# A graph network's pair stage: gathers issued in step with TensorE, later row stores, and no wait for TensorE's own products

### Which function is being tuned?

```python
h_proj = jnp.einsum('nd,rde->rne', h, relation_weight)   # 32 relations, made before this stage
t_r = h_proj[etype, src]                                 # rows of sources, one per edge
h_r = h_proj[etype, dst]                                 # rows of destinations, one per edge
att = jnp.sum(t_r * jnp.tanh(h_r + efeat), axis=-1)
...
msg = h[src] * a[:, None]
```

### What was edited?

Five things change, all in `relation_rows` and `Tiles`. POOL's loop is written out, without the copy of the indices to `stage`, and its four columns of a pair batch wait for `paired`, that is until TensorE has finished the batch two before. ACT's store of a full buffer moves from the end of its half turn to the third batch of the next. TensorE no longer waits for its own products and `hot_used` is gone: VectorE waits for the count of products instead, and `counted` begins at 7. `psP` takes four PSUM banks in place of two, and each half of a batch waits only for the same half of the batch two before. ACT's first turn stands outside the loop.

```diff
--- before.py
+++ after.py
@@ -567,14 +567,14 @@
         self.iota = s.ps("iota_w", [P, P, 2], bf16)
         self.ps = s.ps("psA", [P, self.RING, 512])
         self.rows_made, self.spread = s.sem("rows_made"), s.sem("iota_spread")
-        self.hot_made, self.hot_used = ([s.sem(f"{n}{k}") for k in range(2)] for n in ("hot_made", "hot_used"))
+        self.hot_made = [s.sem(f"hot_made{k}") for k in range(2)]
         self.stored = [s.sem(f"tile_stored{k}") for k in range(tiles)]
         self.counted, self.moved = s.sem("counted"), s.sem("moved")
 
     def one_hots(self, c, v, tile, k):
 
 
-        v.wait_ge(self.hot_used[k], tile + 1)
+        v.wait_ge(self.counted, tile * self.NG + (self.NG if k else self.FIRST))
         n, lo = self.UNITS[k].stop - self.UNITS[k].start, self.UNITS[k].start
         at = bass.ds(tile * TS + lo, n) if not isinstance(tile, int) else slice(tile * TS + lo, tile * TS + lo + n)
         c.link(v.tensor_copy(self.cols[:, k, :, 0:n, :], self.g.colsT[:, :, :, at].rearrange("p w e s -> p w s e")))
@@ -598,8 +598,7 @@
         for e in range(2):
             pe.transpose(self.iota[:, e * (P // 2):(e + 1) * (P // 2), :].rearrange("p w e -> p (w e)"), self.numbers[:, e, :],
                          self.unit[:, :]).then_inc(self.spread, 1)
-        for k in range(2):
-            pe.sem_inc(self.hot_used[k], 1)
+        pe.sem_inc(self.counted, self.NG)
 
     def products(self, pe, i, r, n):
 
@@ -613,9 +612,6 @@
                 last = pe.matmul(self.bank(r, n)[:, j * TC:(j + 1) * TC], self.hot[:, k, st, :, e],
                                  self.hot[:, k, self.WIDE + st, 0:TC, e], start=e == 0, stop=e == 1)
         last.then_inc(self.counted, 1)
-        if n in (self.FIRST - 1, NG - 1):
-            pe.wait_ge(self.counted, tile * NG + n + 1)
-            pe.sem_inc(self.hot_used[k], 1)
 
     def bank(self, r, n):
         return self.ps[:, (r * self.NG + n) % self.RING]
@@ -630,7 +626,7 @@
         tile, m = i * self.tiles + r, min(self.GS, TS - n * self.GS)
         if n == 0:
             act.wait_ge(self.stored[r], i * 16 + 16)
-        act.wait_ge(self.counted, tile * self.NG + n + 1)
+        act.wait_ge(self.counted, tile * self.NG + (self.NG + n + 1))
         act.activation(self.tile[:, r, :, n * self.GS * WD:(n * self.GS + m) * WD],
                        self.bank(r, n)[:, 0:m * TC].rearrange("p (s a) -> p a s", a=NB), ACT.Copy).then_inc(self.moved, 1)
 
@@ -656,19 +652,19 @@
     UNIT_AT = {0: (0, 1), 3: (1, 0), 5: (1, 1), 7: (2, 0), 10: (2, 1), 12: (3, 0)}
     parts_at = [[divmod(q, Tiles.NG) for q in range(TB * Tiles.NG * n // (2 * M), TB * Tiles.NG * (n + 1) // (2 * M))]
                 for n in range(2 * M)]
-    assert M * BP * NCH == NP and TB * (NCH // 2) == NT and TB * Tiles.NG % Tiles.RING == 0
+    assert K % M == 0 and M * BP * NCH == NP and TB * (NCH // 2) == NT and TB * Tiles.NG % Tiles.RING == 0
     with phase(nc) as s:
-        stage, rows = s.sb("stage_i", [P, 2, K], i32), s.sb("rows_s", [P, 2, K, 2 * D])
+        rows = s.sb("rows_s", [P, 2, K, 2 * D])
         locs, near = s.sb("pair_loc", [P, 2, PC * CE], u8), s.sb("near", [P, 2, W], bf16)
         hot, window = s.sb("pair_hot", [P, 2, W]), s.sb("window", [P, 2, BP, D])
         run, same = s.sb("pair_run", [P, 2, PC, D]), s.sb("same_c", [P, 2, PC])
         lane_i, lane = s.sb("lane_i", [P, 1], i32), s.sb("lane", [P, 1])
-        psP = s.ps("psP", [P, 2, BP * D])
+        psP = s.ps("psP", [P, 2, 2, 512])
+        pair_sum = lambda n, j: psP[:, n % 2, j // (BP // 2), j % (BP // 2) * D:(j % (BP // 2) + 1) * D]
         got = [s.pool_sem(g, k) for k in range(2)]
         two = lambda name: [s.sem(f"{name}{k}") for k in range(2)]
         locs_in, window_in, run_out, t_out, x_out = (two(n) for n in ("locs_in", "window_in", "run_out", "t_out", "x_out"))
-        dve_c, copied, staged, numbered, laned, told = (
-            s.sem(n) for n in ("dve_c", "copied", "staged", "numbered", "laned", "told"))
+        dve_c, numbered, laned, told = (s.sem(n) for n in ("dve_c", "numbered", "laned", "told"))
         paired, neared, hot_ready, chained = (s.sem(n) for n in ("paired", "neared", "hot_ready", "chained"))
         tiles = Tiles(nc, g, s, TB)
         batch = lambda i, n: i * (2 * M) + n
@@ -723,15 +719,16 @@
 
             @block.gpsimd
             def _(pool):
-                c = Chain(pool, copied)
                 pool.iota(lane_i[:, :], pattern=[[1, 1]], base=-1, channel_multiplier=-1).then_inc(numbered, 1)
-                with pool.Fori(0, NCH // 2) as i:
-                    c.begin(i, 2)
-                    for k in range(2):
-                        pool.wait_ge(t_out[k], i * 16 + 16)
-                        pool.wait_ge(x_out[k], i * 16 + 16)
-                        gather_columns(pool, g.hpx, 2 * D, g.hpST, stage, rows, c, i, k, got, staged)
-                c.end(NCH // 2)
+                for x in range(NCH):
+                    i, k = divmod(x, 2)
+                    pool.wait_ge(t_out[k], i * 16 + 16)
+                    pool.wait_ge(x_out[k], i * 16 + 16)
+                    for j in range(K):
+                        if j % (K // M) == 0:
+                            pool.wait_ge(paired, x * M + j // (K // M) + 1)
+                        pool.indirect_dma_start(rows[:, k, j, :], None, g.hpx,
+                                                bass.IndirectOffsetOnAxis(g.hpST[:, x * K + j:x * K + j + 1], 0)).then_inc(got[k], 16)
 
             @block.tensor
             def _(pe):
@@ -745,9 +742,10 @@
                             skip_runtime_bounds_check_because="bounded where the table is made")[1]
                         pe.wait_ge(window_in[n % 2], i * (16 * M) + (n // 2 + 1) * 16)
                         pe.wait_ge(hot_ready, batch(i, n) + 1)
-                        pe.wait_ge(chained, batch(i, n) * BP + 9)
                         for j in range(BP):
-                            last = pe.matmul(psP[:, n % 2, j * D:(j + 1) * D], hot[:, n % 2, j * CE:(j + 1) * CE],
+                            if j in (0, BP // 2):
+                                pe.wait_ge(chained, batch(i, n) * BP + (5 + j))
+                            last = pe.matmul(pair_sum(n, j), hot[:, n % 2, j * CE:(j + 1) * CE],
                                              window[:, n % 2, bass.ds(rel[j], 1), :].rearrange("p o c -> p (o c)"),
                                              start=True, stop=True)
                         last.then_inc(paired, 1)
@@ -771,7 +769,15 @@
                     act.wait_ge(neared, batch(i, n) + 1)
                     act.activation(hot[:, n % 2, :], near[:, n % 2, :], ACT.Relu, bias=1.0, scale=-1.0).then_inc(hot_ready, 1)
 
-                def turn(i, last):
+                def store_rows(i, k):
+                    x = i * 2 + k
+                    act.wait_ge(got[k], i * (16 * K) + 16 * K)
+                    act.dma_start(g.t_rows.rearrange("p (j c) -> p j c", c=D)[:, bass.ds(x * K, K), :],
+                                  rows[:, k, :, 0:D]).then_inc(t_out[k], 16)
+                    act.dma_start(g.x_src.rearrange("(j p) c -> p j c", p=P)[:, bass.ds(x * K, K), :],
+                                  rows[:, k, :, D:2 * D]).then_inc(x_out[k], 16)
+
+                def turn(i, first, last):
                     for n in range(2 * M):
                         k, m = divmod(n, M)
                         if n + 1 < 2 * M:
@@ -780,18 +786,17 @@
                             pair_hots(i + 1, 0)
                         for r, part in parts_at[n]:
                             tiles.move(act, i, r, part)
-                        if m == M - 1:
-                            x = i * 2 + k
-                            act.wait_ge(got[k], i * (16 * K) + 16 * K)
-                            act.dma_start(g.t_rows.rearrange("p (j c) -> p j c", c=D)[:, bass.ds(x * K, K), :],
-                                          rows[:, k, :, 0:D]).then_inc(t_out[k], 16)
-                            act.dma_start(g.x_src.rearrange("(j p) c -> p j c", p=P)[:, bass.ds(x * K, K), :],
-                                          rows[:, k, :, D:2 * D]).then_inc(x_out[k], 16)
+                        if m == 2 and k == 0 and not first:
+                            store_rows(i - 1, 1)
+                        if m == 2 and k == 1:
+                            store_rows(i, 0)
 
                 pair_hots(0, 0)
-                with act.Fori(0, LAST) as i:
-                    turn(i, False)
-                turn(LAST, True)
+                turn(0, True, False)
+                with act.Fori(1, LAST) as i:
+                    turn(i, False, False)
+                turn(LAST, False, True)
+                store_rows(LAST, 1)
                 for k in range(2):
                     act.wait_ge(t_out[k], (NCH // 2 + 1) * 16)
                     act.wait_ge(x_out[k], (NCH // 2 + 1) * 16)
@@ -818,7 +823,7 @@
                         at = m * BP + j
```

(2 more changed lines are left out.)

### What does the profiler show before the change?

One profiled execution on the slowest core, in us unless ns is written; L12 is line 12 of the kernel. 1 busy time (PEld: TensorE's weight loads), 2 busy tenths in 40 slices (PEclk: granted clock), 3 DMA queues, 4 the chain that ended last, 5 costly groups with the idle time before them and its releaser, 6 DMA issues. The chain is left out here.

```text
span 7172.5 us, 104019 instructions
## 1 busy us (share of the span) xinstructions
PE 4169.5 (58%) x26738; PEld 3399.1 (47%) x26809; DVE 4872.8 (68%) x7367; ACT 2366.3 (33%) x3637; POOL 3656.5 (51%) x4209
## 2 busy tenths in 40 slices
PE   5888888100039854666652555554497555554496
PEld 2788887100029854555551333333495332233495
DVE  4666667696831115767664998886676998886675
ACT  5455555112802214656651222221221212221220
POOL 3677667000120016777753777775361777774351
PEclk9555555555559876777776876667797877776795
DMA  8788888895538852433324777775563777775561
GB/s 324 221 251 245 239 250 243 231 244 222 223 57 296 282 182 102 144 112 143 112 106 62 194 200 201 201 201 149 112 145 91 197 201 200 201 201 153 109 143 49
DMA packets 1472936, 1297.84 MB, mean 181 GB/s; under 512 B 1258057, under 2 KB 1297631, under 8 KB 1459902
## 3 DMA queue, kind: packets, MB, share of 16 engines
q1 hardware_dynamic: 902078, 663.49, 30.5%
q0 software_dynamic: 168608, 443.33, 23.2%
q10 hardware_dynamic: 402144, 189.78, 9.6%
HBM read 943.87 MB, written 351.34 MB: 181 GB/s over the span
## 5 line engine op out<-in xcount | busy, mean ns | idle before, releaser
L2398 POOL DMA_INDIRECT rows_p<-node_rows,stage_i x1632 | 1545.2, 947 | 718.0 <-issue 706.1
L2452 PE MATMUL psZ<-parts_r,hot_t 128*128 x4896 | 1121.3, 401 | 820.0 <-DVE lz L2533 810.1
L2452 PEld LDWEIGHTS psZ<-parts_r,hot_t 128*128 128x128 bf16 x4896 | 595.5, 122 | 1351.7 <-issue 1017.4
L260 POOL DMA_INDIRECT rows_s<-hpx,stage_i x784 | 746.8, 953 | 270.8 <-issue 246.2
L260 POOL DMA_INDIRECT both<-table,stage_i x784 | 742.6, 947 | 263.8 <-issue 239.0
L750 PE MATMUL psP<-window,pair_hot 128*128 x3136 | 709.8, 420 | 138.6 <-DVE pair_run L820 91.4
L2541 DVE TENSOR_TENSOR psZ<-psZ,rows_p 128x1320 f32<-128x1320 f32 x408 | 625.6, 1533 | 206.4 <-DMA rows_p<-node_rows,stage_i 179.6
L750 PEld LDWEIGHTS psP<-window,pair_hot 128*128 128x128 f32 x3136 | 679.9, 328 | 172.1 <-issue 171.6
L2489 ACT ACTIVATE near<-locs,node_lane 128x1536 bf16<-128x1536 uint8 x136 | 214.2, 1575 | 1464.9 <-DMA locs<-loc_rows 1464.8
L820 DVE SCALAR_TENSOR_TENSOR pair_run<-pair_run,same_c,psP 128x64 f32<-128x64 f32 x1568 | 439.9, 281 | 326.4 <-PE psP L750 272.0
L2825 PE MATMUL ps_steps<-A,xs 128*65 128x125 f32 x5184 | 576.6, 271 | 138.8 <-DMA xs<-x_src 79.4
(11 more groups left out here) (534 smaller groups left out, 6882.5 us busy)
## 6 DMA issues: line engine op xcount, KB each, us to landing
tile<-adj SPq DMA_DIRECT2D x168, 781.2 KB, 4.7
xs<-x_src SPq DMA_DIRECT2D x432, 128.0 KB, 3.0
x_src<-rows_p SPq DMA_DIRECT2D x204, 256.0 KB, 4.0
hpx<-stage ACTq DMA_DIRECT2D x25, 2048.0 KB, 7.0
window<-hpx SPq DMA_DIRECT2D x196, 256.0 KB
dst_runs<-pair_run SPq DMA_DIRECT2D x28, 1792.0 KB, 7.2
eaT<-in_ea SPq DMA_DIRECT2D x28, 1792.0 KB, 6.9
adj<-tile SPq DMA_DIRECT2D x42, 781.2 KB, 8.5
```

The source lines that it names most:

```text
L260: pool.indirect_dma_start(buf[:, k, j, 0:width] if width == buf.shape[3] else buf[:, k, j, D:2 * D], None, table, bass.IndirectOffsetOnAxi ...
L2398: pool.indirect_dma_start(rows[:, k, j, :], None, g.node_rows, bass.IndirectOffsetOnAxis(stage[:, k, j:j + 1], 0)).then_inc(got[k], 16)
L2452: last = pe.matmul(psZ[:, n % 2, j, 0:ZH], hot[:, k, col * CE:(col + 1) * CE], parts[:, bass.ds(at[col], 1), q, :].rearrange("p o c -> p ( ...
```

### How fast was the old version?

| what | value |
|---|---|
| time, median of 3 runs | 7174.22 us |
| the profiled execution's own time | 7174.02 us |
| its span | 7172.5 us |
| mean granted TensorE clock of the span | 0.697 |
| TensorE busy, of the span | 4169.5 us (58%) |
| VectorE busy | 4872.8 us (68%) |
| ScalarE busy | 2366.3 us (33%) |
| GpSimd busy | 3656.5 us (51%) |
| pair batches of the changed stage, first to last `run` instruction | 205.1 to 1282.3 us |

### What was expected?

The prediction took the order of work on TensorE to bound the pair stage (1077 us). Taking 91.4 us of idle gives about 986, near GpSimd's floor; with 25 to 30 given back, net about 62: 7174 to 7112 us, range 7070 to 7160.

### Did it help?

About level: a run takes 0.18% more time than it did.

The kernel after the change takes 7178.48 us (median of 40 runs, 7154.22 to 7199.23), the kernel before 7169.44 us (median of 40, 7149.65 to 7178.89; the 7174.22 us further up were the median of 3). The ratio over all runs is 1.0018, with a 95% interval of 1.0012 to 1.0024: it got slower by 0.18%, 13 us in the mean and 9 us in the median. 7112 us was forecast, within 7070 to 7160. In the profiled execution (7174.91 us, span 7173.4 us) the pair stage, from the first sum in `run` to the last, took 1091.4 us (201.7 to 1293.1 us), and in the kernel before 1077.2 us (205.1 to 1282.3 us).

What follows compares the result with a forecast made beforehand.

Steps and rivals of the forecast that it cites:

- TensorE's wait for its own products: Pair stage: 91.4 us of idle in 85 pieces, read as this wait plus index loads behind it, which the change removes.
- Its store still holds it up once a half turn: ScalarE's row store in the pair stage: the 33.5 us of TensorE's waits for ScalarE's one-hots were to stay.
- The strongest way to the other side: Pair stage: tied gathers make 196 batches wait 0.6 us more, losing 118 us, time about 7200; slower by over 0.3%: 0.06.
- GpSimd's floor: Pair stage: GpSimd's 744 us busy plus 246 us of issue between gathers set a lower limit of 990 us.
- giving back 25 to 30 us: Pair stage: waits return with TensorE, GpSimd and VectorE's one-hots close together, costing 25 to 30 of the 91 us.
- The split of `psP`: Pair stage's PSUM banks, four in place of two: claimed to be worth little, some 5 us.
- The last store behind the loop: The last row store, now after the pair stage's loop, may add a few us.

### Why was the prediction wrong?

**The main cause of the measured outcome.** The change takes out a wait of TensorE that alone is worth 53 us (7124.53 against 7177.52 us), and it moves ScalarE's row store to a moment at which SyncE has just issued a 1.8 MB store of sums. There the issue of `x_src`, the second half of the row store, holds ScalarE for 9.0 us in place of 3.9 (medians; 8.7 to 9.9 us in 22 of 28 half turns, 5.7 to 6.5 in five). TensorE's wait for ScalarE's one-hots grows from 33.5 to 187.9 us, and the gain is gone. The move alone made the kernel before 115 us slower (7292.35 us). With the store alone put back the whole change took 7127.44 us, 50 us less than the kernel before beside it; with it two batches later, 7110.21 us, 67 us less; as it stands it takes 7178.48 against 7169.44. With the tie of the gathers left out the change took 7193.22 us and the issue 8.9 us, so the tie is not the cause. Moving SyncE's store three batches earlier shortened the issue to 4.04 us but not the time (7184.62 us), because TensorE then waited elsewhere, by inference for its window loads.

**TensorE's wait for its own products: right.** The prediction read 91.4 us of idle, which the profile puts down to VectorE's sums, as the wait for products that the change takes out. With that wait alone out, the row fell to 23.5 us, and in the whole change to 12.8. So TensorE's instruction stream had waited for its own products, as predicted. With that wait alone out, 67.9 us less on the row became 48.5 us less of stage; the wait for the one-hots grew by 44.1 us meanwhile.

**"Its store still holds it up once a half turn": the step that failed.** The prediction let the 33.5 us of waits for one-hots stay, as if the store cost ScalarE the same wherever it stood. The term was 33.5 us and measured 187.9. The prediction had the duration of the issue at the old place, where the nearest store of the sums is 16 to 20 us away, and used it for the new one. The code says where SyncE's store goes: in the fifth batch of a half turn SyncE waits for `paired`, which has come when TensorE has finished the third batch, and the moved row store follows ScalarE's last move of the third batch. Both thus hang on the same batch of TensorE. That the two stores would meet could be read before any run. What the meeting costs could not: the trace of the kernel before has no row store just behind a store of the sums.

**The strongest way to the other side: right place, wrong carrier.** It was to be more DMA traffic, with windows or rows late in every batch. The DMA share of the stage did not rise (0.83 to 0.82), no wait for windows shows in the change, and the delay came once a half turn for about 5 us more and not 196 times for 0.6. That its 118 us are close to the 115 us of the moved store alone is chance.

**GpSimd's floor and giving back 25 to 30 us: about right once the collision is gone.** Predicted was 986 us plus 25 to 30 for the stage, and 62 us less for the kernel; with the store two batches later the stage took 1008.1 us and the kernel 67 us less (7110.21 us). GpSimd, which waited 112.6 us for TensorE in the change, then waited 8.5; its 738.4 us busy and 266.7 us of issue fill 1005 of the 1008 us, where the prediction had put its floor at 990. The total agrees, but in part by luck: the waits for the one-hots were then 70.4 us and not the 33.5 that were to stay, and the row of TensorE's own products kept 30.8 us. The split of `psP` was put at 5 us; it was not tried by itself. Together with the tie and the written-out gathers it brought nothing measurable with the store at its old place.

**The last store behind the loop: small, as said.** The stage in which the rows are used began 10.9 us later, and the pair stage had ended 10.8 us later, so the store itself adds next to nothing.

**Pieces that do not add up.** Minus 53 and plus 115 make plus 62, and the change is at plus 9. Put the other way, with the store at its new place the rest of the change is worth 114 us (7292.35 against 7178.48), with the store at its old place 50. Two things differ in the run with the moved store alone: GpSimd waits 161.7 us for stores to land (36.5 before), and TensorE still waits 90.8 us in the row of its own products. The written-out, tied gathers have no such wait for stores (none in the change; 105.1 us where the tie was left out, at a ratio of 1.0015 against 1.0018). So this wait was not the limit in the change. Whether it was in the kernel with the moved store alone, and how the 53 us between plus 62 and plus 9 come about, stays open.

The Trainium skill, in DMA: Bandwidth & Descriptors, section Queues, rings and completion order, says that each DMA engine takes turns between the queues that have work for it; that agrees with ScalarE's store being slowed while SyncE's 1.8 MB are under way (`t_rows`, its first half, landed 14.2 us after its issue in the change, and 6.4 us after it where SyncE's store was issued three batches earlier; medians), though no run here shows the turns themselves. The same page, section Issuing engines are not separate DMA queues, calls the time that an issue takes on the sequencer "usually small relative to the DMA itself"; here the issue of `x_src` took 3.9 us of the 14.0 us to its landing before the change, and 8.9 of 16.2 us in the collision with the gathers untied (medians), on an engine that TensorE waits for, and the measurement decides.

### What carries over to other kernels?

A DMA issue is time of the engine that issues it, and that time depends on what else is on the DMA engines at that moment: before moving a large store, write down when every other queue issues its large transfers, on both sides of the move, and keep them apart by more than the time that one takes to land (7.1 us here; 9.4 us and more apart, the issue was short, and 2.8 to 3.2 us apart it was still 5.7 to 6.5 us; in between nothing was measured). The engine that the profile names for a wait is inferred: TensorE's idle time was put down to VectorE's sums in 85 pieces of 1.08 us, but the code has 84 waits of another kind, and the run with that wait alone taken out confirmed the second reading. And a change in several parts can hold a gain and a loss of the same size; only running the parts apart shows that 67 us were to be had.

### What did the runs show of the hardware?

The issue of an 896 KB store of 256-byte pieces right behind another of the same size on the same queue took 3.85 to 4.04 us (medians of five kernels in which SyncE's 1.8 MB store stood 9 to 20 us away, the last store of the stage apart) and 8.5 to 9.0 us (medians of three kernels) when in most half turns it had been issued some 0.3 to 1.1 us before the pair. At 2.8 to 3.2 us before the pair, five times in the changed kernel, it took 5.7 to 6.5 us, and once, at 2.4 us, 7.8 us (the last store of the kernel that stores two batches later). The first store of the pair took 0.38 us to issue either way. Why the issue waits at all, and for what, no run shows.

Moving SyncE's store away from ScalarE's and next to its other loads brought the issue to 4.04 us and still no gain in time (7184.62 us): the heap moved to the queue that loads the windows, and TensorE's pieces that name the windows went from none to 40.1 us.

TensorE's granted clock in the stage, close to its lower level of 1.2 GHz in both kernels, was 0.51 before and 0.53 after the change, with its pair matmuls at 709.8 and 683.1 us busy for the same work. Later in the same execution, the stage that starts its matmuls at 2134.3 us before started them 15.7 us later after the change, and its last one came only 8.2 us later (2614.5 and 2622.7 us), at 0.90 and 0.91 of the full clock; at the end of the span 0.9 us of the delay were left. That is one profiled execution of each kernel. Over 40 runs each the change costs 9 us in the median and 13 in the mean, against 10.8 us by which the pair stage ended later (it took 14.2 us more, but began 3.4 us earlier). How much of a delay of the stage later stages take back is thus not shown.
